# Register tables of block numbers: 32-bit entries on 16-byte boundaries in place of 16-bit entries

**Profile.** One profiled execution on the slowest core, in us unless ns is written; L12 is line 12 of the kernel. 1 busy time (PEld: TensorE's weight loads), 2 busy tenths in 40 slices (PEclk: granted clock), 3 DMA queues, 4 the chain that ended last, 5 costly groups with the idle time before them and its releaser, 6 DMA issues. The chain is left out here.

```text
span 9537.6 us, 114972 instructions
## 1 busy us (share of the span) xinstructions
PE 6564.4 (69%) x20679; PEld 3697.7 (39%) x20679; DVE 6221.0 (65%) x20621; ACT 1221.5 (13%) x3342; POOL 6419.2 (67%) x6535
## 2 busy tenths in 40 slices
PE   0477517777777777777566665777774777787777
PEld 0244303333333333333333334666663434443333
DVE  7577618888566656665777777777777555545555
ACT  0000000000000000000333333444442000010000
POOL 2777777777677767776666654555553777727776
PEclk9988756666666666667776677787876777766666
DMA  2233311111211121112111121111112222222222
GB/s 44 47 70 71 75 13 52 52 52 52 61 53 53 53 61 53 53 53 60 47 47 47 46 42 46 43 43 41 43 42 44 53 53 53 53 49 53 53 53 61
DMA packets 392309, 486.57 MB, mean 51 GB/s; under 512 B 134290, under 2 KB 297944, under 8 KB 391350
## 3 DMA queue, kind: packets, MB, share of 16 engines
q0 software_dynamic: 206816, 377.82, 17.1%
q1 hardware_dynamic: 181770, 99.98, 3.7%
q10 hardware_dynamic: 3020, 1.36, 0.1%
HBM read 443.16 MB, written 37.85 MB: 50 GB/s over the span
## 5 line engine op out<-in xcount | busy, mean ns | idle before, releaser
L1185 PE MATMUL PS<-OH,RING 128*128 128x256 f32 x9684 | 4319.8, 570 | 1491.0 <-issue 504.6
L1185 PEld LDWEIGHTS PS<-OH,RING 128*128 128x128 f32 x9684 | 2118.4, 261 | 3673.4 <-DVE OH L602 1636.5
L1697 POOL DMA_INDIRECT RING<-TAB,IDX x2418 | 2307.2, 954 | 803.3 <-issue 503.8
L614 DVE TENSOR_TENSOR RA<-RA,PS 128x256 f32 x2418 | 1008.0, 417 | 967.4 <-PE PS L1185 823.9
L614 DVE TENSOR_TENSOR RB<-RB,PS 128x256 f32 x2424 | 1015.6, 419 | 911.6 <-PE PS L1185 674.5
L1676 POOL DMA_INDIRECT REC<-RC x800 | 950.5, 1188 | 263.6 <-issue 242.6
L602 DVE TENSOR_SCALAR OH<-IOTA,KEY,WE 128x256 f32<-128x256 f32 x2418 | 1076.8, 445 | 49.4 <-ACT RA L1493 49.4
L1713 POOL DMA_INDIRECT RING<-TABQ,IDX x806 | 777.8, 965 | 441.7 <-PE PS L1271 230.1
L1697 POOL DMA_INDIRECT RING<-TABM,IDX x808 | 764.7, 946 | 395.7 <-issue 198.4
L1271 PE MATMUL PS<-OH,RING 128*128 128x256 f32 x1612 | 729.7, 596 | 340.1 <-ACT OH L1517 336.7
L1697 POOL DMA_INDIRECT RING<-TABN,IDX x808 | 765.8, 948 | 293.0 <-issue 190.2
(11 more groups left out here) (371 smaller groups left out, 6286.3 us busy)
## 6 DMA issues: line engine op xcount, KB each, us to landing
RING<-in_edge_attr_dram SPq DMA_DIRECT2D x808, 64.0 KB
RING<-TAB,IDX POOLq DMA_INDIRECT x2418
RING<-TABN,IDX POOLq DMA_INDIRECT x808
RING<-TABM,IDX POOLq DMA_INDIRECT x808
RING<-TABQ,IDX POOLq DMA_INDIRECT x806
REC<-RC POOLq DMA_INDIRECT x800, 2.6
TAB<-HN SPq DMA_DIRECT2D x18, 512.0 KB, 3.2
RING<-TABG,IDX POOLq DMA_INDIRECT x544
```

The costliest lines, as they stand in the source:

```text
L614: v.tensor_tensor(sl, sl, PS[k % 4][:, 0:WN], ALU.add).then_inc(s_ad, 1)
L1185: t_.matmul(PS[t % 4][:, 0:WN], GD[:, t % 16, :], OH[:, t % 4, :], start=True, stop=True).then_inc(s_mm, 1)
L1697: p.indirect_dma_start(GD[:, t % 16, :], None, table, bass.IndirectOffsetOnAxis(ap=idx[:, t:t + 1], axis=0)).then_inc(s_ring[t % 16], 16)
```

**Old kernel.**

- time, median of 3 runs: 9538.56 us (9535.17 to 9542.91)
- the profiled execution: time, span: 9539.35 us, 9537.6 us
- PE (TensorE) busy: 6564.4 us, 69%
- DVE (VectorE) busy: 6221.0 us, 65%
- POOL (GpSimd) busy: 6419.2 us, 67%
- ACT (ScalarE) busy: 1221.5 us, 13%
- granted TensorE clock, mean: 0.716 of full speed

**Task.**

```python
h = jnp.maximum(_layernorm(x), 0.0)
x = x + L0(src, edge_type_200, dst, h)       # three times: segment_sum(rel_w[rels] * h[tails], heads), then tanh(. @ W);
                                             # then a softmax over all edges and an attention-weighted segment_sum
x = x + L1(h, edge_index)                    # GAT: softmax over the edges of each target, 8 heads, segment_sum
x = x + L2(h, edge_index, edge_attr_128)     # mean over neighbours: x_nei[src] + edge_attr @ w_edge_W.T
x = x + L3(h, edge_index, edge_type_2)       # one of two linear maps by edge type, segment_sum
```

**Patch.** The tables in DRAM (TW0, TW1) and in SBUF (WTAB0, WTAB1) have 32-bit entries instead of 16-bit ones. The two SBUF tables become rows 0 and 32 of one tile that is allocated first. `window`, which reads them, stands as it was, at all its callers. The small tile from which the DRAM tables are written becomes 32-bit too.

```diff
+        WTAB = sb("WTAB", [64, NTB * 128], I32)
         XS = sb("XS", [128, NT, D])
...
+        WTAB0, WTAB1 = WTAB[0:1, :], WTAB[32:33, :]
...
-        WTAB0 = sb("WTAB0", [1, NTB * 128], I16)
-        WTAB1 = sb("WTAB1", [1, NTB * 128], I16)
...
-        I16A = sb("I16A", [128, 16], I16)
+        TWI = sb("TWI", [128, 16], I32)
...
-        TW0 = dram("TW0", (NTB, 128), I16)
-        TW1 = dram("TW1", (NTB, 128), I16)
+        TW0 = dram("TW0", (NTB, 128), I32)
+        TW1 = dram("TW1", (NTB, 128), I32)
...
-            v.tensor_copy(I16A[:, 0:NTB], W0F).then_inc(prep.sem, prep.one("tw0"))
+            v.tensor_copy(TWI[:, 0:NTB], W0F).then_inc(prep.sem, prep.one("tw0"))
...
-            v.tensor_copy(I16A[:, 8:8 + NTB], W1F).then_inc(prep.sem, prep.one())
+            v.tensor_copy(TWI[:, 8:8 + NTB], W1F).then_inc(prep.sem, prep.one())
...
-            s_.dma_start(TW0.rearrange("b p -> p b"), I16A[:, 0:NTB], allow_slow_non_contiguous=True).then_inc(s_tput, 16)
+            s_.dma_start(TW0.rearrange("b p -> p b"), TWI[:, 0:NTB], allow_slow_non_contiguous=True).then_inc(s_tput, 16)
...
-            s_.dma_start(TW1.rearrange("b p -> p b"), I16A[:, 8:8 + NTB], allow_slow_non_contiguous=True).then_inc(s_tput, 16)
+            s_.dma_start(TW1.rearrange("b p -> p b"), TWI[:, 8:8 + NTB], allow_slow_non_contiguous=True).then_inc(s_tput, 16)
```

More of the change, by code:

```diff
@@ L10 @@
 I32 = mybir.dt.int32
-I16 = mybir.dt.int16
 AX_X = mybir.AxisListType.X
```

**Outcome.** The kernel now needs 3.8% less time.

The kernel takes 9179.69 us (median of 8 runs, 9170.38 to 9191.76) against 9538.49 us before (8 runs): the ratio is 0.9624, 95% interval 0.9613 to 0.9634, or 359 us less. The profiled execution after has a span of 9191.2 us, 346 us under that of before; its time, 9192.98 us, lies 13 us above the median.

The account below looks back on a forecast made before the run. VectorE's stalls at table reads were taken to cost time only where GpSimd's gathers or SyncE don't set the pace: 165 + 130 + 5 = 300 us off 9538, so 9238 us; about 9120 at best, 9538 if unchanged, 10,090 if slower.

Parts of the forecast that it names:

- A 32-bit read fetches several registers at once; 1.4 us a read: Table reads into 16 registers: 32-bit entries take between 0.9 and 1.8 us, taken as 1.4, 2.2 us less for a read.
- The score pass gains 165 us, no more than GpSimd's gathers allow: Score pass: two reads less 2.2 us, 51 times, are 224 us, but GpSimd's 1008 us floor leaves 165.
- The GAT pass gains 130 us: GAT pass: VectorE's read saves 51 x 2.2 = 112 us, and TensorE's shrinking read some more: 130.
- The layer, mean and typed sums gain next to nothing, since GpSimd issues gathers back to back: Layer sums and two later sums: GpSimd's gathers, 1.25 us each, set the pace and hide the reads; nothing gained.
- 5 us besides the score and GAT passes: Last term of the predicted sum 165 + 130 + 5 = 300 us, assigned to no pass.
- The pass over the edge attributes gains nothing because SyncE feeds its tiles: Edge attribute pass: SyncE feeds the tiles, so nothing is counted, though 112 us would be the most.
- the 112 that the prediction called the most: Edge attribute pass: the upper limit of its gain, 51 x 2.2 = 112 us.
- The strongest way to slower, a cost by bytes: Table reads: 64 bytes take 7.2 us, score and GAT passes grow by 550 us, to 10,090; 917 ns row speaks against.

**Why the prediction was right, and where its steps were off.**

The change saved 359 us of 9538 (9180 us measured, 9238 predicted), and the cause is the length of one instruction: a read of 16 registers from the table fell from 3587 to 1099 ns on VectorE and from 3787 to 1104 on TensorE, and in two of the eight passes over the edges, the scores and GAT, the engines stood still for it with nothing to hide it. With the reads of the score pass alone made slow again 168 us came back, with those of GAT alone 171.

- *A 32-bit read fetches several registers at once; 1.4 us a read.* Right in kind, and 1.10 us measured. The other 32-bit read of the kernel before (917 ns for eight registers) had shown that 224 ns for a register is no fixed price. But that is a read from DRAM on SyncE, and to carry its price over to reads from SBUF on VectorE was a guess that came off. The prediction put it down to the width. It is width and place together: with the 32-bit tables moved by 4 bytes, and all else kept, a read took 3607 ns and the kernel 9542.9 us; with 16-bit entries put where the 32-bit ones were quick (the same byte offset in two more partitions) the reads were slow too. That the new tables started where a quick read is possible was part of the change, but no part of the prediction's reasoning. How many entries one fetch brings isn't shown: no run shows the inside of the read. The Trainium skill ("Runtime: NRT & Kernel Launch", Instruction fetch mechanics) gives about 200 ns for a register, even in bulk. The reads before agree (224 ns). The reads after do not (69 ns), and the measurement decides.

- *The score pass gains 165 us, no more than GpSimd's gathers allow.* Right: with the score pass alone put back to 16 bits the kernel took 9347.4 us, 168 more. VectorE lost 292 us at its two reads before and 49 after, but of these 243 us the gathers of the pass could use only 156 (1187 to 1031 us): GpSimd needs 1.25 us for a gather, about 1008 us for 806, and VectorE now waits 82 us for gathered rows. The other 14 us came behind the last gather, where the next pass now starts 107 us later instead of 121.

- *The GAT pass gains 130 us.* Too small: with GAT alone put back to 16 bits on both engines the kernel took 9351.1 us, 171 more. The term took VectorE's read at its own length, 51 reads of 2.2 us, and a little for TensorE's. VectorE's reads alone cost 163 us, more than 51 x 2.49 = 127: the transposes on TensorE and the work on ScalarE behind them start later as well (TensorE waits 138 us longer for VectorE), but what adds the 36 us stays open. TensorE's reads alone cost 71 us. Together they cost 171 and not 234: one lies in the other's shadow. This term holds 41 of the 59 us by which the sum fell short, or 24 of 46 between the two traces, where this pass is 154 us shorter; with the same quick reads it varied by 22 us between executions.

- *The layer, mean and typed sums gain next to nothing, since GpSimd issues gathers back to back.* Right: with the six summing passes put back to 16 bits, two thirds of VectorE's reads slow again, the kernel took 9183.89 us, 4 more than with all reads quick. In the traces the three layers took 3127 us before, 3115 after and 3126 with these reads slow again, so they did gain some 11 us; the mean and the typed sum changed by less than 2. The prediction's sum holds 5 us besides the score and GAT passes and does not say for what.

- *The pass over the edge attributes gains nothing because SyncE feeds its tiles.* The number was right by luck, for the reason was wrong. That pass did become shorter, from 770 to 618 us, so SyncE did not set its pace: VectorE did, busy for 584 of the 618 us after. The 152 us are more, too, than the 112 that the prediction called the most, and more than the reads' own 51 x 2.49 = 127; TensorE's clock rose in this pass as well (last section). But the layers need the records that GpSimd scatters meanwhile, 800 of them at about 1.5 us each, and the last scatter does not depend on VectorE's reads in that pass (it starts at 1357 us after, at 1356 with those reads slow again): VectorE's wait for the records grew from 217 to 369 us. When the attribute pass was made slow again it ended 153 us later, and the end of the kernel did not move by more than 4 us. The gain is there, behind GpSimd.

- *Not in the sum:* about 10 us ahead of the layers. The first write of the table to DRAM landed 35.0 us after its issue with 2-byte entries and 29.2 us with 4-byte ones (28.7 to 29.7 in the six other kernels run with them), and the scatter of the records, which waited 15.3 us for its own earlier writes around these transfers, now waits 5.0. No run undid this alone; every run with 32-bit entries in DRAM started the layers at 1372 to 1376 us against 1383.

With 168 for the scores, 171 for GAT and 4 for all the sums, the runs give 343 of the 359 us; the 10 us at the start are in none of them, and the rest is within the spread of the runs.

- *The strongest way to slower, a cost by bytes* (7.2 us for 64 bytes), fell: twice the bytes took 1099 ns in place of 3587, less than a third.

**What to carry to other kernels.**

Keep tables that are read into registers as 32-bit entries and mind where their groups start: 16 entries from a multiple of 64 bytes past the start of a tile allocated first cost 1.10 us instead of 3.6. The width without the place, or the place without the width, buys nothing. Which other starts are quick was not tried. Before counting a saved stall, ask of each stage which engine ends it: nine reads per 16 tiles got quicker on VectorE, and only the three in the score and GAT passes, with TensorE's in GAT, were worth more than some 10 us. And two engines' stalls in one loop don't add up, while a stall at the head of a chain through three engines can cost more than its length (163 us for 127 here), so price them by putting back one, then the other, then both.

**What the runs showed of the hardware.**

- A read of 16 registers from SBUF on VectorE: 1099 ns with 32-bit entries in the tile that is allocated first, each group at a multiple of 64 bytes from its start; 3607 ns with the same entries 4 bytes further on; 3587 ns with 16-bit entries. TensorE takes 1104, 3803 and 3787 ns.
- TensorE's granted clock in the attribute pass rose from 0.84 to 1.00 of full speed, so from a mixture of its two levels (1.2 and 2.4 GHz) to 2.4 GHz throughout, where it no longer stood still for some 3 us at each read. With the reads of the summing passes at 16 bits again it was back at 0.84:

```profile
354.00:1124.00 770.00, 570.21 (x1616) 330.78 (x1616) 582.01 (x1617) 0.00 (x0) 612.69 (x517) 0.84 0.32 70
```

```profile
343.00:962.00 619.00, 523.65 (x1616) 242.29 (x1616) 584.15 (x1619) 0.00 (x0) 492.73 (x415) 1.00 0.37 87
```

```profile
344.00:1110.00 766.00, 568.71 (x1608) 330.69 (x1609) 580.29 (x1608) 0.00 (x0) 609.29 (x515) 0.84 0.32 71
```

These are the pass before, after, and with the reads slow again: window and its length, busy us and instructions of PE, PEld (TensorE's loading of weights), DVE, ACT and POOL, granted clock, DMA share, GB/s. So the quick reads raised this clock; whether the standing still had held it down, or something else that goes with slow reads, was not tried apart. In the three layer sums the clock went the other way, 0.67 before, 0.61 after and 0.67 with the slow reads, and the lower clock did not make them longer (3127, 3115 and 3126 us).
